# One stretch of 64-row matmuls a period instead of two, and the dense chunk in column halves

**Trace summary.** How to read it: one execution, slowest core, us unless ns; L and a number is a source line. 1 busy time by engine, 2 the same in 40 slices (tenths; PEclk the granted TensorE clock), 3 DMA queues, 4 the chain that set the end, 5 groups by cost and what they waited for, 6 DMA issues and landing times.

```text
span 3440.5 us, 87686 instructions
## 1 busy us (share of the span) xinstructions
PE 3402.3 (99%) x36464; PEld 1915.8 (56%) x36464; DVE 2952.9 (86%) x4565; ACT 2655.2 (77%) x4747; POOL 947.9 (28%) x920
## 2 busy tenths in 40 slices
PE   6999999999999999999999999999999999999999
PEld 3555555555555555555555555555555555555554
DVE  8888888888888888888888888888888888888887
ACT  5787877778777787777877778787787877878776
POOL 2222322323232232322323223232232322323222
PEclk9999999999999999999999999999999999999999
DMA  3112221222212222222221212222122221222112
GB/s 120 37 55 81 67 80 42 71 78 69 81 54 71 64 71 84 61 60 63 78 83 58 69 50 87 74 61 75 48 81 75 60 84 40 80 80 67 47 32 93
DMA packets 218636, 234.82 MB, mean 68 GB/s; under 512 B 27776, under 2 KB 153728, under 8 KB 218240
## 3 DMA queue, kind: packets, MB, share of 16 engines
q1 hardware_dynamic: 218240, 229.22, 22.6%
HBM read 136.33 MB, written 34.08 MB: 50 GB/s over the span
## 4 chain that ended last, share of the span: by engine, by line
PE 97%; DVE 2%; ACT 0%; DMA 0%; issue 0%; POOL 0%; SPq 0%; DVEq 0%; ACTq 0%
PE turned L345 40%; PE scores L431 22%; PE att_acc L440 21%; PE turned L452 14%; DVE neg_max L746 1%; DVE pT L754 1%; PE scores L345 0%; DMA pT<-x 0%; DVE w_qkv L834 0%; PE scores L356 0%; DVE xn L901 0%; DVE k_nat L797 0%; DVE stats L710 0%; DVE w_proj L864 0%; ACT xn L598 0%
## 5 line engine op out<-in xcount | busy, mean ns | idle before, releaser
L746 DVE TENSOR_REDUCE neg_max<-scores 128x1 f32<-128x1024 f32 x1024 | 1251.9, 1223 | 454.5 <-PE scores L431 447.2
L619 ACT ACTIVATE pT<-turned 128x512 f16<-128x512 f32 x2048 | 1111.3, 594 | 483.9 <-PE turned L452 480.4
L754 DVE TENSOR_TENSOR pT<-turned,pT 128x512 f16<-128x512 f32 x2048 | 1309.3, 681 | 3.0 <-ACT pT L619 3.0
L608 ACT ACTIVATE probs<-scores,neg_max 128x1024 f32<-128x1024 f32 x1024 | 1143.9, 1117 | 8.1 <-DVE neg_max L746 6.5
L431 PE MATMUL scores<-k_nat,q_nat 64*128 64x512 f16 x3072 | 837.9, 380 | 4.2 <-ACT probs L608 3.6
L431 PE MATMUL scores<-k_swap,q_swap 64*128 64x512 f16 x3072 | 837.9, 380 | 0.0
L452 PEld LDWEIGHTS turned<-ident,probs 64*128 64x128 f32 x16384 | 671.7, 139 | 215.7 <-DVE pT L754 13.3
L440 PE MATMUL att_acc<-pT,v_sb 128*64 128x512 f16 x6144 | 761.4, 383 | 0.1
L345 PE MATMUL turned<-xn,w_qkv 128*128 128x512 f16 x3072 | 711.3, 381 | 5.1 <-DVE w_qkv L834 5.0
L452 PE MATMUL turned<-ident,probs 64*128 64x64 f32 x16384 | 674.6, 222 | 11.7 <-DVE pT L754 11.6
L345 PEld LDWEIGHTS turned<-xn,w_qkv 128*128 128x128 f16 x3072 | 280.9, 98 | 328.5 <-DVE w_qkv L834 5.1
(11 more groups left out here) (74 smaller groups left out, 1591.2 us busy)
## 6 DMA issues: line engine op xcount, KB each, us to landing
x_in<-x SPq DMA_DIRECT2D x240, 256.0 KB, 3.3
q_swap<-q_nat SPq DMA_DIRECT2D x256, 128.0 KB, 2.4
recip_rows<-recip_dram SPq DMA_DIRECT2D x256, 128.0 KB, 3.1
resid<-x SPq DMA_DIRECT2D x128, 256.0 KB, 3.4
out<-out_sb SPq DMA_DIRECT2D x120, 256.0 KB, 2.4
k_swap<-k_nat SPq DMA_DIRECT2D x128, 128.0 KB, 2.4
recip_dram<-recip_turned SPq DMA_DIRECT2D x512, 1.0 KB
att<-att_spare SPq DMA_DIRECT2D x32, 256.0 KB, 3.1
```

What stands on the lines that cost most here:

```text
L608: nc.scalar.activation(probs[:, t % 2, :], scores[:, t % 2, :], ACT.Exp, bias=neg_max[:, t % 4:t % 4 + 1], accum_out=row_sum[:, t // 8 % 2 ...
L619: nc.scalar.activation(pT[:, half % 2, 0, :, tile, q0:q0 + HD], turned_bank(J, bank).rearrange("p (s q) -> p s q", q=HD), ACT.Copy)\
L746: nc.vector.tensor_reduce(neg_max[:, t % 4:t % 4 + 1], scores[:, t % 2, :], AX.X, ALU.max, negate=True).then_inc(max_ready, 1)
L754: nc.vector.tensor_tensor(part[1], turned_bank(J, bank).rearrange("p (s q) -> p s q", q=HD), part[0], ALU.subtract).then_inc(pT_lo, 1)
```

**Old kernel.**

- median of three runs: 3442.24 us (3440.97 to 3442.72)
- the profiled execution, its own time: 3442.27 us
- its span: 3440.5 us
- TensorE matmul busy: 3402.3 us (99%)
- VectorE busy: 2952.9 us (86%)
- ScalarE busy: 2655.2 us (77%)
- GpSimd busy: 947.9 us (28%)
- TensorE's share of the chain that ended last: 97%

**Task.**

```python
xn = groupnorm(x, 32 groups) * norm_g + norm_b               # x: (16, 512, 1024)
q, k, v = split(einsum('oc,bcs->bos', qkv_w, xn) + qkv_b)    # each (16, 8 heads, 64, 1024)
w = softmax(einsum('bhct,bhcs->bhts', q * scale, k * scale))
a = einsum('bhts,bhcs->bhct', w, v)
out = x + einsum('oc,bcs->bos', proj_w, a) + proj_b
```

**Change tried.** In a period TensorE now does: turn of the first tile, both score tiles, turn of the second tile, one attend, the chunk, the other attend. The second turn's banks are the third bank and the one that the first turn filled first; the chunk uses the one that the first turn filled second. Each matmul of a chunk is issued as two, one for each half of its output's partitions (64 columns of the weights). ScalarE copies all four turned banks before its two exponentials and drains the chunk last; VectorE subtracts the first turn's banks, takes both maxima, then subtracts the second turn's. VectorE's, GpSimd's and the DMA queue's smaller steps (splits, statistics, normalising, swaps) move by up to a period to fit that order; those lines, and the tables of step numbers, are left out below.

```diff
-        def turned_bank(J, bank):
-            return turned[:, (2 * J + bank) % 3, :]
+        def turned_bank(J, tile, bank):
+            return turned[:, (2 * J + 2 * tile + bank) % 3, :]
 
         def dense_bank(J):
-            return turned[:, (2 * J + 2) % 3, :]
+            return turned[:, (2 * J + 1) % 3, :]
 
...
             def split_product(dst, w, r, n, count):
 
                 for j, (i, k) in enumerate(((0, 0), (1, 0), (0, 1))):
-                    last = nc.tensor.matmul(dst, w(i), r(k), start=n == 0 and j == 0, stop=n == count - 1 and j == 2)
+                    for h in range(2):
+                        at = slice(h * HD, (h + 1) * HD)
+                        last = nc.tensor.matmul(dst[at, :], w(i)[:, at], r(k), start=n == 0 and j == 0,
+                                                stop=n == count - 1 and j == 2)
                 return last
 
...
                 pe.wait_ge(probs_ready, 2 * J + 1)
+                if J == 0:
+                    pe.wait_ge(*drained(-1, BEFORE[-1]))
+                else:
+
+                    pe.wait_ge(pT_lo, 4 * J)
+                turn_tile(J, 0)
+
...
                     score_tile(c)
-
-
-                if J == 0:
-                    pe.wait_ge(*drained(-1, BEFORE[-1]))
-                elif chunk_at(b, j - 1):
+                pe.wait_ge(probs_ready, 2 * J + 2)
+                if scored:
+                    score_tile(c + 1)
+
+                if J and chunk_at(b, j - 1):
+
                     pe.wait_ge(*drained(b if j else b - 1, chunk_at(b, j - 1)))
 
-                if J:
-                    pe.wait_ge(pT_lo, 4 * J - 1)
-                turn_tile(J, 0)
-
-                if J:
-
-                    pe.wait_ge(pT_lo, 4 * J)
-                if chunk:
-                    dense_chunk(b, chunk, dense_bank(J))
-                elif J >= 4:
+                pe.wait_ge(pT_lo, 4 * J + 1)
+                turn_tile(J, 1)
+
+                if J >= 4:
                     begin_half(b, j, J)
                     attend(J // 4 - 1, 2 * (j % 4), False)
+                if chunk:
+
+                    pe.wait_ge(pT_lo, 4 * J + 2)
+                    dense_chunk(b, chunk, dense_bank(J))
+                if J >= 4:
+                    attend(J // 4 - 1, 2 * (j % 4) + 1, j % 4 == 3)
 
...
-                pe.wait_ge(probs_ready, 2 * J + 2)
-                if scored:
-                    score_tile(c + 1)
-
-                pe.wait_ge(pT_lo, 4 * J + 2)
-                turn_tile(J, 1)
-                if J >= 4:
-                    if chunk:
-                        begin_half(b, j, J)
-                        attend(J // 4 - 1, 2 * (j % 4), False)
-                    attend(J // 4 - 1, 2 * (j % 4) + 1, j % 4 == 3)
 
...
-            def turned_hi(J, tile, bank):
-                act.wait_ge(turned_ready, 4 * J + 2 * tile + bank + 1)
+            def turned_hi(J, tile):
                 half, t = J // 4, J % 4 * 2 + tile
-                if t == 0 and bank == 0 and half >= 2:
+                if t == 0 and half >= 2:
 
                     act.wait_ge(att_done, half - 1)
-                q0 = t // 2 * P + bank * HD
-                nc.scalar.activation(pT[:, half % 2, 0, :, tile, q0:q0 + HD],
-                                     turned_bank(J, bank).rearrange("p (s q) -> p s q", q=HD), ACT.Copy)\
-                    .then_inc(pT_hi, 1)
+                for bank in range(2):
+                    act.wait_ge(turned_ready, 4 * J + 2 * tile + bank + 1)
+                    q0 = t // 2 * P + bank * HD
+                    nc.scalar.activation(pT[:, half % 2, 0, :, tile, q0:q0 + HD],
+                                         turned_bank(J, tile, bank).rearrange("p (s q) -> p s q", q=HD),
+                                         ACT.Copy).then_inc(pT_hi, 1)
 
...
                 chunk = chunk_at(b, j)
-                turned_hi(J, 0, 0)
-                turned_hi(J, 0, 1)
-                if scored:
-                    exp_tile(b, 2 * j + 2)
-                if chunk:
-                    drain_dense(b, dense_count(b, *chunk[1:]), chunk, dense_bank(J))
+                turned_hi(J, 0)
                 if not final:
                     normal_hi_at(b, 2 * j)
                 if first and 2 * j == 8:
                     act.wait_ge(w_proj_loaded, 16)
                     nc.scalar.activation(w_proj[:, 0, :, :], w_proj_in, ACT.Copy, scale=W_SCALE).then_inc(w_hi, 1)
-                turned_hi(J, 1, 0)
-                turned_hi(J, 1, 1)
+                turned_hi(J, 1)
                 if scored:
+                    exp_tile(b, 2 * j + 2)
                     exp_tile(b, 2 * j + 3)
-                if not final:
-                    normal_hi_at(b, 2 * j + 1)
+                if chunk:
+                    drain_dense(b, dense_count(b, *chunk[1:]), chunk, dense_bank(J))
 
...
-            def turned_lo(J, tile, bank):
-                dve.wait_ge(pT_hi, 4 * J + 2 * tile + bank + 1)
+            def turned_lo(J, tile):
                 half, t = J // 4, J % 4 * 2 + tile
-                q0 = t // 2 * P + bank * HD
-                part = [pT[:, half % 2, i, :, tile, q0:q0 + HD] for i in range(2)]
-                nc.vector.tensor_tensor(part[1], turned_bank(J, bank).rearrange("p (s q) -> p s q", q=HD), part[0],
-                                        ALU.subtract).then_inc(pT_lo, 1)
+                for bank in range(2):
+                    dve.wait_ge(pT_hi, 4 * J + 2 * tile + bank + 1)
+                    q0 = t // 2 * P + bank * HD
+                    part = [pT[:, half % 2, i, :, tile, q0:q0 + HD] for i in range(2)]
+                    nc.vector.tensor_tensor(part[1],
+                                            turned_bank(J, tile, bank).rearrange("p (s q) -> p s q", q=HD),
+                                            part[0], ALU.subtract).then_inc(pT_lo, 1)
 
...
                     scale_att(J // 4 - 2)
+
+                if first and t == FOLD_STEP + 2:
+                    fold_bias(dense_count(b, "f", 0, 0))
+                if not final and t == MEAN_STEP + 2:
+                    gn_mean_read(dense_count(b, "g", 0, 0), scores[:, 0, 0:HALF])
+                if not final and t == VARIANCE_STEP + 2:
+                    gn_variance(b, dense_count(b, "g", 0, 1), scores[:, 0, 0:HALF])
+                turned_lo(J, 0)
                 if scored:
                     max_tile(b, t + 2)
-                turned_lo(J, 0, 0)
-                turned_lo(J, 0, 1)
+                    max_tile(b, t + 3)
+                if final and j == PERIODS - 1:
+                    invert_sums(HB * B - 1)
+                turned_lo(J, 1)
+
+
...
-                if scored:
-                    max_tile(b, t + 3)
-                if first and t == FOLD_STEP:
-                    fold_bias(dense_count(b, "f", 0, 0))
-                if not final and t == MEAN_STEP:
-                    gn_mean_read(dense_count(b, "g", 0, 0), scores[:, 0, 0:HALF])
-                if not final and t == VARIANCE_STEP:
-                    gn_variance(b, dense_count(b, "g", 0, 1), scores[:, 0, 0:HALF])
-                if final and j == PERIODS - 1:
-                    invert_sums(HB * B - 1)
-                turned_lo(J, 1, 0)
-                turned_lo(J, 1, 1)
-                if not final and t in STATS_STEPS[1::2]:
-                    c = STATS_STEPS.index(t) // 2
-                    dve.wait_ge(gn_done, 20 * b + 20 + 3 * c + 2)
-                    gn_aggregate(c)
-                if not final and t == MEAN_STEP:
-                    gn_deviation(b)
 
```

More of the change, by code:

```diff
@@ L49 @@
 LAST_SCALED = [1, 3]
-NORMALISE_STEPS = [32, 34, 36, 38, 42, 44, 46, 46]
-XN_HI_STEPS = [38, 40, 41, 42, 44, 46, 47, 48]
-X_STEPS = [0, 0, 0, 0, 4, 6, 8, 10, 12, 14, 16, 18, 39, 41, 42, 43]
+NORMALISE_STEPS = [32, 34, 36, 38, 40, 42, 44, 46]
+XN_HI_STEPS = [36, 38, 40, 42, 44, 46, 48, 50]
+X_STEPS = [0, 0, 0, 0, 4, 6, 8, 10, 12, 14, 16, 18, 37, 39, 41, 43]
 X_BUFS = 4
@@ L355, in dense_chunk @@
                     src = mean_var[:, :, 0] if part == 0 else c_var[:, :]
-                    last = nc.tensor.matmul(bank[:, 0:CT], group_mean[:, :], src, start=True, stop=True)
+                    for h in range(2):
+                        at = slice(h * HD, (h + 1) * HD)
+                        last = nc.tensor.matmul(bank[at, 0:CT], group_mean[:, at], src, start=True, stop=True)
                 elif kind == "f":
@@ L451, in turn_tile @@
                         rows = slice(bank * HD, (bank + 1) * HD)
-                        last = nc.tensor.transpose(turned_bank(J, bank)[:, s * HD:(s + 1) * HD],
+                        last = nc.tensor.transpose(turned_bank(J, tile, bank)[:, s * HD:(s + 1) * HD],
                                                    probs[rows, tile, s * P:(s + 1) * P], ident[rows, rows])
@@ L855, in period @@
                         normalise(b, n)
+                    if t - 2 in STATS_STEPS[1::2]:
+                        c = STATS_STEPS.index(t - 2) // 2
```

(23 more changed lines are left out.)

**After the run.** Change in run time: +4.3%.

The changed kernel takes 3588.34 us (3587.79 to 3589.52, four runs) against 3442.05 us for the kernel before (four runs): a ratio of 1.0426, 95% interval 1.0412 to 1.0440. That is 146 us slower, about 0.285 us for each of the 512 periods. The profiled execution has a span of 3587.8 us at a granted clock of 0.997 of full speed (2.4 GHz); the kernel before had 1.00.

What follows compares the result with a forecast made beforehand. TensorE was taken to bound the kernel, with 97% of the chain of waits. Per period, 0.21 us lost against 0.13 gained gave some 30 us on the 3442.05 us before: 3470 us, range 3400 to 3515.

Steps and rivals of the forecast that it cites:

- the right sign: Whole kernel: the change was predicted slower, net 0.06 to 0.08 us a period; chance of slower 0.62.
- The wait: Second turn of a period: TensorE waits 0.16 us for the first turn's first bank to come free.
- a chain of 2.05 us: First turn's start to its first bank free: 0.69 to ScalarE's start, copy 0.594, subtract 0.681, two handoffs.
- The 0.69 from turn to copy: Chain's first term: turn start to ScalarE's start, 0.69 us, read from the profile before.
- 0.04 for a handoff between engines: In the chain that frees the bank: some 0.04 us for each of two handoffs, estimated.
- The time covered: TensorE's work while the bank is being freed: turn 0.59 plus two score tiles of 0.65, 1.89 us.
- A turn that waited: Second turn, having had to wait: takes 0.71 us instead of 0.66.
- One passage from 64-row to 128-row work and back saved: TensorE's period: passage paid once instead of twice, about 0.13 us back, 67 us over 512 periods.
- The column halves counted as even: Chunk in column halves: as many paired columns as before, so no gain or loss counted.
- VectorE's loop: Two maxima, four subtracts and the chain: about 6.1 us a period, below TensorE's period.
- The sum: Per period: 0.21 us lost against 0.13 gained, net 0.06 to 0.08 us slower, some 30 us in all.
- the rival: Subtract reaches the bank before the second score tile ends; no wait, 67 us stay, 3375 us; chance of faster 0.29.

**Why the forecast had the right sign and missed the size.**

The forecast was 3470 us, with a range of 3400 to 3515 us; measured were 3588 us. The main cause of the loss is a wait of TensorE: the second turn of a period reuses the bank that the first turn filled first, and that bank is copied by ScalarE and subtracted by VectorE too late. The proof is a kernel with that one wait taken away, all else of the change kept (a quarter of the low parts was made from other data): 3387.9 us, that is 200 us less.

- **The wait was forecast, and it was mis-sized; this is the step that failed.** The forecast set a chain of 2.05 us, from the start of the first turn to the freed bank, against 1.89 us of TensorE's work, and so a wait of 0.16. Measured, as medians, were a chain of 2.22 us (turn to copy 0.75, copy to subtract 0.63, subtract 0.69, subtract to turn 0.15) against 1.84 us (turn 0.55, scores 1.29): a wait of 0.38. Two terms had no measurement in the new place. The 0.69 from turn to copy came from a turn behind score tiles; in the new order the first turn stands behind an attend, and its copy starts 0.75 after it. And 0.04 for a handoff between engines was a guess that no row showed: the one from ScalarE to VectorE is about 0.04, the one from VectorE to TensorE 0.15. The time covered was over-estimated by 0.05, mainly as a turn behind an attend hands on after 0.55 and not 0.59. In a difference of two numbers near 2 us, errors of 0.17 and 0.05 more than doubled the wait.
- **A turn that waited was put at 0.05 us more.** Right: 0.64 to the next start instead of 0.59.
- **One passage from 64-row to 128-row work and back saved, put at 0.13 us a period.** Right in kind, a little small: without the wait the period is 6.44 us against 6.61 before, 0.17 us. Not all of it reaches the end: the kernel without the wait is 54 us faster, not 87 (0.17 x 512). The fourteen images in the middle are 4.2 us shorter each (207.7 against 211.9 us from first turn to first turn), and not 5.4, as the periods around the group statistics, where VectorE has no pause, stay long. The first and the last image are 3.7 and 1.9 us longer than before; why was not traced.
- **The column halves counted as even.** Right as a price: with the halves alone the old kernel took 3446.8 us, 1.0016 of its time. But in the new order they are worth 116 us, which the forecast put at nothing: with whole columns the changed kernel took 3704 us. The forecast spoke of rows only, but the price is for any change of the tile's shape. An estimate of that kernel without its wait, which was not run, adds up its stretches (0.55 + 1.29 + 0.59 + 0.77 + 2.69 + 0.77 = 6.66 us), and nothing of the passage saved is left against 6.61: both kernels change the shape four times a period, the change with halves twice. The Trainium skill, page "TensorEngine Tiling (Array Packing)", section "Tiling Modes", says that changing the tiling mode drains TensorE. The traces agree that a change costs time: 0.22 us a period for two changes between 128 x 64 and 128 x 128.
- **VectorE's loop, put at 6.1 us, stays below TensorE's period.** Right for most periods, not for all: with the one wait gone the median period is what TensorE's own stretches add up to, while VectorE is busy for 88% of the span. But in two periods of an image, where VectorE also works on the group statistics, its loop takes 7.1 us with hardly a pause.
- **The sum and the rival.** The forecast's own terms, 0.21 lost against 0.12 to 0.14 won, give 0.07 to 0.09 us a period, or 36 to 46 us; its 0.06 to 0.08 and 30 us are a little low. Its rival, in which the wait vanishes and the kernel takes 3375 us, did not come; with the wait taken away the kernel took 3387.9 us. The sign rested on a margin smaller than the error of the chain. That this error lengthened the wait, and so kept the sign, was luck.

The account of the 146 us: a period lost 0.38 + 0.05 to the wait and won 0.17, together 0.26, or 133 us for 512 periods. Over all periods the mean loss is 0.285, as the first and the last image and the periods around the group statistics lost more.

A wait can't be traded for a passage here. With one attend moved ahead of the second turn the wait was gone, but the kernel took 3504.6 us: a 64-row stretch that is one turn alone costs 0.27 us a period, more than the 0.17 that the kernel before paid for its second stretch.

**What to carry to other kernels.**

When a reorder puts work that shares a buffer closer together, write the chain that frees the buffer beside the time that covers it, and take each term from a place with the same neighbour in front; where the two are within a few tenths, the range has to hold both outcomes. Each handoff between engines is a term to be measured, not a rounding. On TensorE, group stretches by the whole shape of the tile, rows and columns, since a pair of changes cost 0.17 to 0.27 us here, and splitting a matmul into column halves to keep the shape was nearly free (5 us in 3442).

**What the runs showed of the hardware that was not expected.**

- The subtract of 128 x 512 took 0.68 us with one source in PSUM. With both sources in SBUF it took 0.69 us where no GpSimd operation ran at its start, and 0.86 us in the median where one did; one that started 0.04 us behind a GpSimd operation took 1.67 us. The Trainium skill, page "SBUF — State Buffer", section "Who interferes with whom", says that a VectorE instruction with two SBUF inputs contends with a GpSimd instruction that reads SBUF, and that the port pair which the two share is an exclusive lock. The trace agrees: that subtract took about 1 us longer than one alone and ended 0.55 us after GpSimd's operation.
- Two weight loads and two matmuls of 64 columns in place of one of 128 made a chunk less than 0.02 us longer (2.71 against 2.70), also where the moving side has only 256 columns (2.74 against 2.73).
- A turn of 16 transposes behind scores hands on after 0.59 us, a turn that waited or that stands alone behind an attend after 0.64 to 0.65, and the first turn behind an attend and ahead of scores after 0.55.
